# Rotary attention: layer-norm powers for eight tiles at once, statistics nine steps ahead of the normalisation

**Profiler page.** One profiled execution on the slowest core, in us unless ns is written; L12 is line 12 of the kernel. 1 busy time (PEld: TensorE's weight loads), 2 busy tenths in 40 slices (PEclk: granted clock), 3 DMA queues, 4 the chain that ended last, 5 costly groups with the idle time before them and its releaser, 6 DMA issues.

```text
span 2083.5 us, 65939 instructions
## 1 busy us (share of the span) xinstructions
PE 1679.0 (81%) x21973; PEld 1436.0 (69%) x22036; DVE 1520.7 (73%) x4033; ACT 1285.5 (62%) x4062; POOL 1440.6 (69%) x2001
## 2 busy tenths in 40 slices
PE   3888888799999766899999799997222399999990
PEld 3777777678888554666666588886211399999990
DVE  3666666578888796788887588887542488888886
ACT  3777777556666586888887477774222366666650
POOL 7999999577777475888887566662788555555550
PEclk9999999999999997999999899998555699999995
DMA  9950000000000001666666100000111111111118
GB/s 337 384 205 2 2 2 2 7 17 18 18 19 18 2 2 52 201 207 204 204 208 207 37 19 19 19 19 4 43 47 50 43 49 51 49 49 51 50 43 246
DMA packets 115464, 167.14 MB, mean 80 GB/s; under 512 B 14466, under 2 KB 73411, under 8 KB 114883
## 3 DMA queue, kind: packets, MB, share of 16 engines
q1 hardware_dynamic: 106690, 145.35, 22.8%
q0 software_dynamic: 8448, 17.58, 2.5%
HBM read 72.39 MB, written 90.49 MB: 78 GB/s over the span
## 4 chain that ended last, share of the span: by engine, by line
PE 37%; POOL 10%; DVE 6%; issue 4%; DMA 2%; ACT 1%; SPq 0%; POOLq 0%; DVEq 0%; ACTq 0%
PE bank L1150 12%; PE bank L1158 6%; POOL sorted_rows L596 6%; PE bank L1285 5%; PE bank L1299 5%; POOL arena L554 3%; DVE arena L1056 3%; PE bank L1242 2%; PE bank L1201 2%; DVE mx L1061 2%; PE bank L1317 1%; DMA arena<-y_tok 1%; PE bank L1215 1%; PE bank L1273 1%; PE bank L1138 1%
## 5 line engine op out<-in xcount | busy, mean ns | idle before, releaser
L724 ACT ACTIVATE arena<-bank 128x512 f32<-128x512 f32 x384 | 230.5, 600 | 194.7 <-PE bank L1285 194.4
L1299 PE MATMUL bank<-v,arena 128*64 128x64 f32 x8192 | 295.0, 225 | 0.0
L1299 PEld LDWEIGHTS bank<-v,arena 128*64 128x64 f32 x8192 | 259.6, 138 | 39.1 <-issue 30.6
L1150 PE MATMUL bank<-xn,arena 128*128 128x128 f32 x2176 | 268.1, 277 | 1.0 <-ACT arena L769 1.0
L1285 PE MATMUL bank<-w_sb,arena 128*128 128x128 f32 x1536 | 244.9, 282 | 24.7 <-POOL arena L554 19.3
L560 POOL TENSOR_TENSOR root<-ss,half 128x20 f32<-128x20 f32 x64 | 262.3, 4098 | 0.0
L1150 PEld LDWEIGHTS bank<-xn,arena 128*128 128x128 f32 x2176 | 256.5, 194 | 1.2 <-issue 1.2
L1285 PEld LDWEIGHTS bank<-w_sb,arena 128*128 128x128 f32 x1536 | 165.7, 142 | 99.9 <-POOL arena L554 47.8
L694 ACT COPY v<-bank 64x64 f32<-64x64 f32 x1024 | 216.1, 211 | 20.0
L454 POOL TENSOR_TENSOR arena<-kT,headmask_sb 128x512 f32<-128x512 f32 x192 | 199.6, 1040 | 10.7 <-ACT kT L678 5.8
L604 POOL DMA_INDIRECT y_tok<-o_sb,y_to x136 | 171.8, 1263 | 23.7 <-DVE y_to L929 18.9
(11 more groups left out here) (189 smaller groups left out, 4480.6 us busy)
## 6 DMA issues: line engine op xcount, KB each, us to landing
sorted_rows<-arena SPq DMA_DIRECT2D x5, 6864.0 KB, 49.7
pos_dram<-arena SPq DMA_DIRECT2D x64, 512.0 KB, 2.9
arena<-pos_dram SPq DMA_DIRECT2D x128, 256.0 KB, 4.2
arena<-sorted_rows SPq DMA_DIRECT2D x136, 66.0 KB, 1.8
ctx_sb<-in_ctx_in SPq DMA_DIRECT2D x128, 64.0 KB, 1.8
arena<-y_tok SPq DMA_DIRECT2D x32, 256.0 KB, 4.0
w_sb<-in_w SPq DMA_DIRECT2D x3, 2048.0 KB, 14.6
out<-x_sb SPq DMA_DIRECT2D x16, 256.0 KB, 3.5
```

The lines of the kernel that those rows point to most:

```text
L724: act.activation(pT[:, k % 2, half * HALF:(half + 1) * HALF], bank[:, 7, :], ACT.Exp, scale=SCALE).then_inc(s["pT_out"], 1)
L1150: mm = pe.matmul(bank[:, 1 + 2 * (k % 2) + n, c * P:(c + 1) * P], w_now[:, k % 2, n, c * P:(c + 1) * P], rows_T[:, k, :], start=True, stop ...
L1299: mm = pe.matmul(half_rows(pv_ps, b)[:, g * PVW:g * PVW + PVN], pT[:, k % 2, g * P + b * S:g * P + (b + 1) * S], v2[:, k, b * PVB + g * PV ...
```

**Old kernel.**

- median of the runs: 2085.27 us
- the profiled execution: its time, its span: 2085.28 us, 2083.5 us
- granted TensorE clock, mean of the span; in 25 to 400 us: 0.922; 1.00
- TensorE, VectorE, ScalarE, GpSimd busy in 200 to 300 us (sublayer a): 82.53, 67.14, 73.97, 97.26 us
- the same in 400 to 425 us (from a to b): 15.24, 7.18, 5.54, 12.13 us
- first statistics (L993), first normalisation (L1009), first head power (L560) start: 17.37, 18.84, 22.87 us
- one bn_stats (L993), one bn_aggr (L1001): 0.28, 0.17 us
- a head power in 96 to 347 us (L560), least and most: 4.152, 4.157 us
- one transposition of the normalised tile (L1183), mean: 0.273 us

**Reference program.**

```python
def _layernorm(x, axis=-1, eps=1e-05):
    m = jnp.mean(x, axis=axis, keepdims=True)
    v = jnp.var(x, axis=axis, keepdims=True)
    return (x - m) / jnp.sqrt(v + eps)

x = x + _L0_attn_ref(_layernorm(x), L0_attn_Wq, L0_attn_Wkv, L0_attn_Wproj)
# in _L0_attn_ref:
q = q / (jnp.linalg.norm(q, axis=-1, keepdims=True) + EPS)
k = k / (jnp.linalg.norm(k, axis=-1, keepdims=True) + EPS)
q = q * cos + _rotate_half(q) * sin
k = k * cos + _rotate_half(k) * sin
...
x = x + _L0_xattn_ref(_layernorm(x), ctx_1024, mask, ...)
x = x + _L0_ffn_ref(_layernorm(x), ...)
x = x + _L1_attn_ref(_layernorm(x), ...)
x = x + _L1_xattn_ref(_layernorm(x), ctx_1024, ...)
x = x + _L1_ffn_ref(_layernorm(x), ...)
```

**Change tried.** The lags of sublayer a from the normalisation on grow by eight, so that statistics are taken nine steps ahead of it. Moments and powers of sublayer a lie in the arrays for all 64 tiles (`mv_all`, `rstd_all`), which sublayer m uses already, and GpSimd takes eight tiles' powers in one pair of instructions, at every eighth step. The semaphore that counts powers gets 8 counts from sublayer a instead of 64, and the waits of the later sublayers follow. Sublayer m, which writes the same arrays, waits in addition for the last normalisation of the sublayers before.

```diff
-        "a": Sublayer("a", ROPE_SIGNALS, dict(ln=0, xn=1, f1=2, raw=3, sums=3, pow=4, units=5, v=5, qk=6, kbd=7, s=7, pv=8, o=9, resid=10)),
+        "a": Sublayer("a", ROPE_SIGNALS, dict(ln=0, xn=9, f1=10, raw=11, sums=11, pow=12, units=13, v=13, qk=14, kbd=15, s=15, pv=16, o=17, resid=18)),
...
+        def powers_of(u, T):
+
+            return T - tiles + batches if u.name in "bde" else T
...
                     pool.tensor_tensor(veps[:, k:k + 1], mv[:, k, 1:2], eps[:, 0:1], ALU.add).then_inc(s["rstd_self"], 1)
-                    pool.wait_ge(s["rstd_self"], T + 1)
+                    pool.wait_ge(s["rstd_self"], powers_of(u, T) + 1)
...
                 def scale_rows(t, k, q):
                     T = t + u.base
-                    pool.wait_ge(s["rstd"], T + 1)
+                    pool.wait_ge(s["rstd"], powers_of(u, T) + 1)
...
                 def powers(n):
                     at = slice(n * BATCH, (n + 1) * BATCH)
                     pool.wait_ge(s["stats"], (n + 1) * BATCH)
+                    if u.name == "m" and n == 0:
+                        pool.wait_ge(shared["xn"], 4 * tiles)
                     pool.tensor_tensor(veps_all[:, at], mv_all[:, at, 1], eps[:, 0:1].broadcast_to([P, BATCH]), ALU.add).then_inc(s["rstd_self"], 1)
                     pool.wait_ge(s["rstd_self"], n + 1)
                     pool.tensor_tensor(rstd_all[:, at], veps_all[:, at], half[:, 0:1].broadcast_to([P, BATCH]), ALU.pow).then_inc(s["rstd"], 1)
+
+                def batch_powers(t, k, q):
+                    if t % BATCH == BATCH - 1:
+                        powers(t // BATCH)
...
                 if name == "a":
-                    stages = [(qk_power, L["pow"]), (rope_straight, L["units"]), (norm_power, L["ln"])]
+                    stages = [(qk_power, L["pow"]), (rope_straight, L["units"]), (batch_powers, L["ln"])]
...
-                    dve.bn_aggr(mv[:, k, :], st[:, k, :]).then_inc(s["stats"], 1)
+                    dve.bn_aggr(mv_all[:, t, :] if u.name == "a" else mv[:, k, :], st[:, k, :]).then_inc(s["stats"], 1)
...
                 def normalize(t, k, q):
                     T = t + u.base
-                    dve.wait_ge(s["rstd"], T + 1)
-                    if not isinstance(t, int):
-                        dve.wait_ge(s["stats_self"], T + L["xn"] + 1)
                     at_least(dve, s["xpose"], T - 3)
+                    if u.name == "a":
+                        dve.wait_ge(s["rstd"], t // BATCH + 1)
+                        dve.tensor_scalar(xn[:, k, :], tile_of(t), mv_all[:, t, 0:1], rstd_all[:, t:t + 1], ALU.subtract, ALU.mult).then_inc(s["xn"], 1)
+                        return
+                    dve.wait_ge(s["rstd"], powers_of(u, T) + 1)
                     dve.tensor_scalar(xn[:, k, :], tile_of(t), mv[:, k, 0:1], rstd[:, k:k + 1], ALU.subtract, ALU.mult).then_inc(s["xn"], 1)
```

**Forecast.** GpSimd was taken to bound sublayer a at 5.83 us a step, then 5.0 us: 58 steps save 48 us, first steps 2 us, less 3 us start and 1 us batch delays: 46 us, giving 2039 us (2027 to 2051 us).

**Effect.** The edit saved 2.2% of the run time.

The changed kernel takes 2039.24 us, the median of four runs (2037.08 to 2042.88), against 2086.03 us of the kernel before beside it: 46.8 us less, a ratio of 0.9779 (95% interval 0.9767 to 0.979).

A forecast was written before the change was run, and what follows sets the result against it.

The forecast's parts named there:

- GpSimd bounds the step: Sublayer a: GpSimd sets the 5.83 us step; a tile's epsilon addition and norm power, 0.94 us, leave it.
- The head power gets shorter: GpSimd in sublayer a: without a norm power before it, the head power starts earlier, 3.54 us instead of 4.16 us.
- TensorE and ScalarE bind next: Sublayer a: the way from output projection to output copy and round again then closes a step of 5.0 us.
- the transposition of the normalised tile: TensorE in sublayer a: adds about 0.25 us to the 4.76 us between output copies in the last steps.
- The rival here: Sublayer a: ScalarE's loop doesn't close and TensorE's own 4.8 us bind, time 2030 us; no chance of its own given.
- The batches: GpSimd, every eighth step of sublayer a: some 2.0 us of work; delays at the seven later batches cost 1 us.
- Start and end: Sublayer a's start: eight early statistics cost 3 us, quicker first steps give 2 us; drain and later sublayers unchanged.
- The rival with a head power that stays at 4.16 us: Sublayer a: head power not shortened, step 5.14 us, time 2047 us; no chance of its own given.
- the fall of TensorE's clock: Denser TensorE gets clock 0.8: 6.0 us a step, about 2095 us; strongest way to slower, slower having chance 0.02.

**Why the prediction was right, and where two of its terms were not.**

The main cause of the 46.8 us: GpSimd set the step of sublayer a, 5.83 us; with the norm's powers out of its step, the step is set by TensorE and ScalarE together, 4.88 us, plus delays at the batches, 4.98 us in the mean of 56 steps. Of the 48.2 us between the two profiled spans, 47.1 us are gained by the end of sublayer a. The prediction said this, with 2039 us as its time. Point by point:

**GpSimd bounds the step, and the norm powers leave it.** The prediction put a tile's addition and power at 0.94 us in a step of 5.83 us. This was right: before, the step was 5.835 us in the mean and GpSimd was busy for 97.3 of 100 us. Running ahead alone doesn't shorten a step: with statistics nine steps ahead but one norm power for each tile the step stayed at 5.83 us, and the time fell by 3.2 us only, since eight more of the last steps had no norm power.

**The head power gets shorter.** The prediction took from the last steps of the trace before that the power of 20 norms takes 3.54 us and not 4.16 us once it no longer starts inside VectorE's spreading of the keys. This was right, and a count of instructions misses it. With nothing changed but the place of the norm power (ahead of the rotation's straight half, no longer ahead of the head power), the head power took 3.54 us, the step 5.25 us, and the kernel 2051.6 us against 2085.93 us: 34 us without taking any work away. In the changed kernel the head power takes 3.54 us in most steps. The two gains don't add, as another way closes the step at 4.88 us: by the prediction's own sum the norm powers alone, with a head power of 4.16 us, would have brought the step to 5.14 us, which no run tried. The Trainium skill, "SBUF — State Buffer", section "Who interferes with whom", states that a VectorE instruction with two SBUF inputs contends with a GpSimd instruction that reads SBUF, and that whichever comes later blocks. For a GpSimd instruction that comes later the trace agrees: the spreading reads two SBUF operands, and a head power that started 0.46 us into it was 0.61 us longer.

**TensorE and ScalarE bind next.** The way from output copy over output projection, two transpositions, ScalarE's copies and exponentials back to the output copy was expected to close a step of 5.0 us. The way was right. It takes 4.87 us in the changed kernel without a gap of over 0.1 us, and with the head powers replaced by multiplications, and GpSimd busy for 48 of 100 us, the step was still 4.87 us. Its size was off: I took the transposition of the normalised tile for 0.25 us on top of the 4.76 us of the last steps before the change, which have none. Behind another instruction it adds 0.11 us; a second one in the same place made the step 0.10 us longer. Over 56 steps this term was 7 us too pessimistic. The run with the second transposition moved the time itself by only 0.3 us, as its longer step hid most delays of the batches; the way is thus shown by the steps of its trace, not by its time.

The rival here was that TensorE's own 4.8 us bind, priced at 2030 us; with 58 steps of 4.8 us in place of 5.0 us its sum is some 2027.5 us. The measured step lies between the two values, so the spacing alone does not tell them apart. What does is a wait: in nearly every step TensorE's weight load stood still 0.2 us for ScalarE's output copy, and 0.11 us of added work on TensorE left that wait at 0.2 us and made the step longer. Were TensorE's own work the bound, there would be no such wait; were the added work off the way that closes the step, the wait would have taken it in.

**The batches.** Their delays were put at 1 us. This was the term that was mis-sized the other way: in 56 steps of 4.88 us they leave 5.8 us. With the seven later batches left out the steps were 4.876 us in the mean, sublayer a ended 7.0 us earlier and the kernel took 2031.0 us. The prediction put the work of a batch at 2.0 us, from eight powers of 1.67 us, and gave no working for the 1 us of delay. Two things came on top of the 1.67 us. At the six batches in the full steps GpSimd first waited 0.7 us for the statistics of the batch's last tile. And of the seven later batches three start their powers right behind the start of VectorE's spreading of the keys and take 2.71 us, and then one step of TensorE is 1.67 us longer; at three others they take 1.77 us and the step is 0.55 us longer (the first of the seven falls ahead of the full steps). How much of the delay the 0.7 us are was not tried.

**Start and end.** The start was put at 3 us lost and 2 us won back. The first head power starts 3.3 us later, the first output projection 0.5 us later. The drain is the same within 0.1 us, and later sublayers moved by about 1 us, where the prediction had nothing. This held within about 1 us.

So 2039 us was met because two wrong terms nearly cancel: 7 us too much in the step, 5 us too little at the batches. The rival with a head power that stays at 4.16 us (2047 us) fell, as the power took 3.54 us; so did the fall of TensorE's clock: at 96.7 us busy in 100 us the granted clock was 1.00, the level of 2.4 GHz, as at 82.5 us before.

**What to carry to other kernels.**

Look at how long the bounding engine's longest instruction takes at the ends of a stage, where its neighbours in the step are missing: here 3.54 against 4.16 us told that its place, and not only its work, cost time. Before you batch or remove small work ahead of such an instruction, try the order: one exchange gave 34 of 47 us. When an engine is taken off the critical path, price the way that closes next by start-to-start times in the trace, not by durations, and price a periodic burst of work with the waits and the contention that it meets, not by its duration alone.

**What the runs showed of the hardware.**

A power on GpSimd that begins while VectorE's two-input instructions run back to back can take longer by what is left of them, less about 0.15 us. Three placements in these traces fit, and in a fourth the power began first and took no longer. Left alone the head power takes 3.54 us and eight norm powers 1.67 us:

| the power starts | from there to the end of VectorE's spreading | it takes longer by |
|---|---|---|
| before: 253.88 us | 0.76 us | 0.61 us |
| after, batch: 202.31 us | 1.20 us | 1.04 us |
| after: 262.60 us, 0.16 us into the first rotation, 0.24 us ahead of the spreading | 1.45 us | 1.31 us |
| norm power moved: 204.97 us, 0.07 us ahead of the first rotation | (1.70 us) | 0 |

The third case of the table, in the changed kernel:

```profile
262.44 0.28 DVE L1054 TENSOR_TENSOR arena<-arena 128x128 f32<-128x128 f32 x1
262.60 4.85 POOL L564 TENSOR_TENSOR root<-ss,half 128x20 f32<-128x20 f32 x1 [0.92 <-DVE ss L1027]
...
262.84 1.21 DVE L462 TENSOR_TENSOR arena<-kT,headmask_sb 128x1024 f32<-128x1024 f32 x1
```

It is not a rule. In nearly the same relation to VectorE the head power at 141.96 us took only 3.72 us, and the spreading 1.24 us. The norm power of the kernel before shows the short delay throughout sublayer a: it starts 0.19 us into the first rotation and takes 0.70 us, against 0.55 us where it starts apart from VectorE's two-input instructions:

```profile
253.20 0.70 POOL L534 TENSOR_TENSOR rstd<-veps,half 128x1 f32<-128x1 f32 x1
```

Nor is it peculiar to powers: the multiplication in the head power's place, 0.22 us alone, started 0.15 to 0.16 us into the first rotation in 55 steps and took 1.53 us in 30 of them, 0.40 us in 21 and 0.22 us in 4. What decides between these was not tried. The reverse doesn't hold for a power: the one at 204.97 us started 0.07 us ahead of the rotation and did not hold VectorE up, whose rotation took 0.29 us and whose spreading 1.21 us inside it. That differs from the Trainium skill, "SBUF — State Buffer", section "SBUF: two separate sides", by which whichever of the two starts first gets the shared port pair for its whole instruction and the other blocks; here the measurement decides, for this instruction. GpSimd's multiplication for the rotation (L572 in the changed kernel) did go with a longer VectorE instruction: the second half product (L1047), 0.23 us elsewhere, took 0.56 us where it started 0.06 us behind that multiplication, at 200.67 us.
